# A perceiver block on eight cores: column-tiled projections, attended halves, the output by feature halves, and reciprocals spread by two small DMAs

## Chip, cores and metric

One Trainium2 chip, 8 cores, one program on all of them (core c has batch c // 2 and owns 32 of that batch's 64 tokens). The metric is the device time of the slowest core in microseconds, without compilation or the host's part.

## What is computed

x is (4, 64, 256), the context (4, 1024, 256). Three blocks follow one another: cross-attention (16 heads of 64) to the context, self-attention (16 heads of 16) with a relative bias, and a causal attention with a mixture of 8 experts. Cut to what the change touches:

```python
x = x + xattn(layernorm(x), ctx)
# xattn: q = xn @ Wq; k = ctx @ Wk; v = ctx @ Wv, 16 heads of 64
#   out = softmax(q k^T / 8) v, heads side by side, then out @ Wo + bo
x = x + attn(layernorm(x), Wq, Wk, Wv, rel_bias, gamma, beta)
#   q = x @ Wq.T, k = x @ Wk.T, v = x @ Wv.T, 16 heads of 16
x = x + ffn(layernorm(x), ...)     # q, k, v again, then top-2 of 8 experts
```

## The kernel before

Every engine's program is written out by hand in one order; semaphores join them, and each engine works strictly in that order. TensorE, `pe`, is called PE in the rows, VectorE DVE, ScalarE ACT, GpSimd POOL; SyncE (SP) issues all the DMAs. PSUM is three tensors of banks of 512 fp32: A (4 banks), B (2) and C (2).

**Cross-attention.** Keys and values are never formed. The 16 heads go as 8 pairs, two groups of 4 (`NPAIR`, `NG`, `RT`). `queries(u)` (L373) makes the queries of a pair, 128 features by 64 tokens, with the whole 128-column slice of Wq as the stationary tile, two k halves accumulated in C bank 0. `absorb(u)` (L385) multiplies them by WkT; ScalarE and VectorE split the result into `qp_hi` and `qp_lo` (`split_query`). `scores(p, h)` (L401) takes three fp32r products per k against the transposed context, then VectorE takes the row maximum, ScalarE the exponentials with their row sums (`exponentials`), `turn(p)` (L428) transposes them on TensorE, and ScalarE and VectorE split the transposes into `PT_hi` and `PT_lo` (`turned`, L732 and its like on VectorE). `attend(g, k, js)` (L441) accumulates, over 8 context tiles and three products each, attended context of 128 features by the group's 512 rows. ScalarE copies it out (`sums_out`), `heads_T` (L461) multiplies it by Wv with a 64-column tile per head, VectorE multiplies by the inverse row sums and writes `OT` (L925, L895), and `out_product(g)` (L477) multiplies by Wo, even pairs into partitions 0 to 63 of C bank 0, odd ones into 64 to 127.

**Inverse row sums.** They are born one per partition (`rowinv`, 128 x 8) and are wanted along the free dimension on all partitions of a head. VectorE takes the reciprocals and spreads them on a diagonal (`invdiag`, L888), TensorE multiplies by a block matrix of ones (`spread_inverses`, L454), ScalarE copies the product to `rinv`.

**Behind it.** VectorE adds the odd half and the residual `xb`, then the even half, to `x1` (L933, L934), takes statistics, waits for GpSimd's power of -0.5 (`rstd`, L1028), and normalises (L832). TensorE, in the meantime, issues 11 matmuls on zeros (`keep_warm`, L356), transposes xn, and `projections(s)` (L532) makes keys and queries of the self-attention, again with 128-column tiles; s = 0 and s = 1 are the two self-attentions. The experts' weights are loaded by SP in four sets of 4 MB, each behind a semaphore of TensorE's progress (`st_mm`, `av_mm`, `o_mm`), since they lie over buffers of the cross-attention.

The lines that set the order around the change:

```python
            turn(NPAIR - 1)
            attend(0, 1, range(JT // 2, JT))
            spread_inverses()
            attend(1, 0, range(JT // 2))
            heads_T(0, 0)
            heads_T(0, 1)
            attend(1, 0, range(JT // 2, JT))
            out_product(0)
            attend(1, 1, range(JT // 2))
            heads_T(1, 0)
            attend(1, 1, range(JT // 2, JT))
            heads_T(1, 1)
            out_product(1)
```

## Time and profile before

| | us |
|---|---|
| median of 3 runs | 127.85 (127.6 to 128.89) |
| the profiled execution | 128.69 |
| its span, slowest core (core 7) | 126.8 |
| spans of its cores 0 to 7 | 122.3, 123.6, 123.1, 122.8, 123.1, 124.4, 122.0, 126.8 |
| granted TensorE clock of cores 5 and 7 | 0.986, 0.985 (the others 0.997 to 1.000) |
| busy on core 7: PE, DVE, ACT, POOL | 115.6, 48.6, 34.7, 19.0 |

The span runs from the first to the last instruction of a core; the rest of the profiled time lies around it. PE's busy time includes the matmuls on zeros. A row of the trace gives start and length in us; successive matmuls overlap, so what one costs is read from the start of the next, or in the chain of waits, which shows only that part. A plain fp32 matmul is two entries in the trace (x8 is four matmuls of the program), a split-precision one (fp32r) and a transpose are one.

### The profile page before, as it was taken

Reading aid. Unit: us, or ns where it says so; the run is one execution under the profiler, and the core shown is the slowest. Engines: PE = TensorE matmul, PEld = TensorE weight load, DVE = VectorE, ACT = ScalarE, POOL = GpSimd, SP = SyncE. Lnnn points to the kernel's source line nnn. Section 1 sums busy time; section 2 is a strip of 40 time slices with the busy share of each in tenths; the row PEclk is TensorE's granted clock in tenths of the full one; section 3 lists DMA queues with packets and bytes.
Section 4 is the critical chain, followed back from the end, with each engine's and each line's share of the span. In section 5 each row is a group of like instructions: output and inputs, shape, how many; then the busy total and the mean of one; then the engine's idle time right before and its main releaser. Section 6 shows DMA issues by size and latency. Waiting matters only on the chain.

```text
span 126.8 us, 2102 instructions; the slowest of 8 cores (122.0 to 126.8 us)
## 1 busy us (share of the span) xinstructions
PE 115.6 (91%) x865; PEld 79.5 (63%) x865; DVE 48.6 (38%) x103; ACT 34.7 (27%) x75; POOL 19.0 (15%) x45
## 2 busy tenths in 40 slices
PE   5983599999999999999999998899999989999950
PEld 2251598988988888888776774376747522446510
DVE  0200904518596667064010003425742568420033
ACT  4001704247665566043302002004000400031300
POOL 6400000599700000000000000300130032000001
PEclk9999679999999999999999999999999999999999
DMA  1879999999600004989699942999999995000000
GB/s 24 115 189 357 367 307 180 260 282 421 266 31 0 0 5 150 233 354 429 207 362 300 408 212 83 274 398 328 295 259 295 388 419 248 10 0 0 5 0 10
DMA packets 4729, 26.85 MB, mean 212 GB/s; under 512 B 712, under 2 KB 1968, under 8 KB 3312
## 3 DMA queue, kind: packets, MB, share of 16 engines
q1 hardware_dynamic: 4720, 26.72, 64.5%
q8 instruction: 7, 0.11, 0.4%
q14 instruction: 2, 0.02, 0.0%
HBM read 26.68 MB, written 0.03 MB: 211 GB/s over the span
## 4 chain that ended last, share of the span: by engine, by line
PE 56%; issue 22%; DMA 8%; DVE 6%; POOL 3%; SPq 1%; ACT 1%; POOLq 0%; DVEq 0%
DMA ctxT_raw<-in_ctxT 8%; PE B L438 6%; PE A L410 5%; PE A L412 5%; PE A L411 5%; PE A L362 3%; PE A L364 3%; PE A L363 3%; PE C L363 3%; PE C L362 3%; PE C L364 3%; PE C L397 2%; PE C L381 2%; POOL rstd L1028 2%; PE C L484 2%
## 5 line engine op out<-in xcount | busy, mean ns | idle before, releaser
L359 PE MATMUL B<-warm 128*128 128x512 bf16 x58 | 16.9, 428 | 1.3 <-POOL warm L1039 1.3
L1028 POOL TENSOR_TENSOR rstd<-mv,pw 64x1 f32<-64x1 f32 (+1 forms) x6 | 3.3, 543 | 83.8 <-DVE mv L826 83.8
L879 DVE TENSOR_TENSOR PT_lo<-B,PT_hi 128x512 fp32r<-128x512 f32 x16 | 10.3, 683 | 6.5 <-ACT PT_hi L700 6.5
L869 DVE TENSOR_REDUCE negmax<-A 128x1 f32<-128x1024 f32 x8 | 9.8, 1221 | 7.3 <-PE A L412 7.3
L410 PE MATMUL A<-ctxT_hi,qp_hi 128*128 128x512 f32 x28 | 11.5, 412 | 0.0
L412 PE MATMUL A<-ctxT_hi,qp_lo 128*128 128x512 f32 x28 | 10.9, 391 | 0.0
L411 PE MATMUL A<-ctxT_lo,qp_hi 128*128 128x512 f32 x28 | 10.9, 391 | 0.0
L700 ACT ACTIVATE PT_hi<-B 128x512 fp32r<-128x512 f32 x16 | 8.7, 599 | 7.1 <-PE B L438 7.1
L359 PEld LDWEIGHTS B<-warm 128*128 128x128 bf16 x58 | 5.5, 108 | 8.0 <-issue 3.3
L729 ACT ACTIVATE X<-A,negmax 128x1024 f32<-128x1024 f32 x8 | 9.0, 1119 | 3.9 <-DVE negmax L869 3.9
L438 PE MATMUL B<-consts,X 128*128 128x128 f32 x64 | 8.3, 272 | 0.0
L438 PEld LDWEIGHTS B<-consts,X 128*128 128x128 f32 x64 | 7.4, 140 | 0.8
L634 PE MATMUL A<-W,xnT 128*32 128x512 f32 x64 | 7.5, 596 | 0.0
L653 PE MATMUL C<-W,hT 128*32 128x256 f32 x128 | 7.3, 380 | 0.0
L362 PE MATMUL A<-PT_hi,ctx_hi 128*128 128x512 f32 x16 | 7.0, 437 | 0.0
L362 PE MATMUL C<-PT_hi,ctx_hi 128*128 128x512 f32 x16 | 6.5, 405 | 0.0
L700 ACT ACTIVATE xnT<-B 128x128 f32<-128x128 f32 (+1 forms) x4 | 1.1, 264 | 19.5 <-PE B L369 19.5
L363 PE MATMUL A<-PT_lo,ctx_hi 128*128 128x512 f32 x16 | 6.3, 392 | 0.0
L364 PE MATMUL A<-PT_hi,ctx_lo 128*128 128x512 f32 x16 | 6.3, 392 | 0.0
L364 PE MATMUL C<-PT_hi,ctx_lo 128*128 128x512 f32 x16 | 6.2, 390 | 0.0
L363 PE MATMUL C<-PT_lo,ctx_hi 128*128 128x512 f32 x16 | 6.2, 390 | 0.0
L424 PE MATMUL A<-ctxT_hi,qp_hi 128*128 128x256 f32 x8 | 3.1, 386 | 3.4 <-DVE qp_lo L861 3.4
(151 smaller groups left out, 178.2 us busy)
## 6 DMA issues: line engine op xcount, KB each, us to landing
W<-in_W SPq DMA_DIRECT2D x8, 2048.0 KB, 15.1
self_w<-in_self_w SPq DMA_DIRECT2D x1, 1536.0 KB, 24.2
ctx_raw<-in_ctx SPq DMA_DIRECT2D x2, 512.0 KB, 15.2
Wv<-in_Wv SPq DMA_DIRECT2D x1, 1024.0 KB, 19.2
Wo<-in_Wo SPq DMA_DIRECT2D x1, 1024.0 KB, 21.0
b1bc<-in_b SPq DMA_DIRECT2D x8, 128.0 KB, 15.3
Wq<-in_Wq SPq DMA_DIRECT2D x2, 256.0 KB, 8.0
WkT<-in_WkT SPq DMA_DIRECT2D x2, 256.0 KB, 8.5
```

What stands on the lines that cost most here:

```text
L359: mm(free, warm[:, 0:P], warm[:, 0:free.shape[1]], start=True, stop=True)
L362: mm(dst, l_hi, r_hi, start=start, stop=False)
L363: mm(dst, l_hi, r_lo, start=False, stop=False)
L364: return mm(dst, l_lo, r_hi, start=False, stop=stop)
L410: mm(dst, qp_hi[:, p, k, :], ctxT_hi[:, h, k, :], start=(k == 0), stop=False)
L411: mm(dst, qp_hi[:, p, k, :], ctxT_lo[:, h, k, :], start=False, stop=False)
L412: last = mm(dst, qp_lo[:, p, k, :], ctxT_hi[:, h, k, :], start=False, stop=(k == KD - 1))
L438: last = nc.tensor.transpose(B[:, b, i * P:(i + 1) * P], X[:, p % XR, j * P:(j + 1) * P], ident)
L700: return nc.scalar.activation(dst, src, ACT.Copy, scale=scale)
L729: nc.scalar.activation(X[:, p % XR, :], score_banks(p).rearrange("p b n -> p (b n)"), ACT.Exp, bias=negmax[:, p:p + 1], accum_out=rowsum[: ...
L869: nc.vector.tensor_reduce(out=negmax[:, p:p + 1], in_=score_banks(p).rearrange("p b n -> p (b n)"), axis=AX_X, op=ALU.max, negate=True).th ...
L879: nc.vector.tensor_tensor(PT_lo[g][:, w, r, :], B[:, b, :].rearrange("p (j n) -> p j n", n=P), f(PT_hi[g][:, w, r, :]), sub).then_inc(lo_o ...
```

## The change

- The query products of the cross-attention and the key and query products of both self-attentions are cut in two by output columns: twice the matmuls, each with a 64-column stationary tile and 64 partitions of output.
- `attend(1, 1)` is cut by rows into pairs 4, 5 (to A) and pairs 6, 7 (to C): 256 moving columns each. `heads_T(1, 1)` and the last output products are interleaved with them.
- `out_product` writes feature half 0 to partitions 0 to 63 of C bank 0 and half 1 to 64 to 127, accumulating over all pairs. The residual `xb` enters it by two matmuls with the identity (`out_start`).
- VectorE takes statistics of the two halves straight from PSUM and aggregates them; x1 is copied out by ScalarE (half 0) and VectorE (half 1), beside GpSimd's power.
- The matrix way of spreading the reciprocals goes. VectorE's reciprocal comes one pair earlier; ScalarE stores `rowinv` transposed to DRAM with two DMAs (`store_inverses`) and, after the copies of pair 6 (`turned(NPAIR - 2)`), waits for them and loads them back, broadcast over 64 partitions each (`load_inverses`).
- 8 instead of 11 matmuls on zeros before the first self-attention; SP waits for one more `av_mm` before W2.

```diff
-            sp.wait_ge(av_mm, NG * KD)
+            sp.wait_ge(av_mm, NG * KD + 1)
...
                 for p in QUERY_UNITS[u]:
                     for k in range(KD):
-                        last = mm(QUERY_BANK[:, p * NQ:(p + 1) * NQ], Wq[:, p // RT, k, (p % RT) * P:(p % RT + 1) * P],
-                                  xnT[:, k, :], start=(k == 0), stop=(k == KD - 1))
+                        for c in range(2):
+                            w = slice((p % RT) * P + c * DH, (p % RT) * P + (c + 1) * DH)
+                            last = mm(QUERY_BANK[c * DH:(c + 1) * DH, p * NQ:(p + 1) * NQ], Wq[:, p // RT, k, w],
+                                      xnT[:, k, :], start=(k == 0), stop=(k == KD - 1), skip_group_check=True)
...
+            def attend(g, k, js, half=None):
+
+                pairs = slice(0, RT) if half is None else slice(half * RT // 2, (half + 1) * RT // 2)
...
-                    last = passes3(ATTENDED[g][:, k, :], ctx_hi[:, j, k * P:(k + 1) * P], ctx_lo[:, j, k * P:(k + 1) * P],
-                                   PT_hi[g][:, j, :, :], PT_lo[g][:, j, :, :], j == 0, j == JT - 1)
+                    last = passes3(attended(g, k, half), ctx_hi[:, j, k * P:(k + 1) * P], ctx_lo[:, j, k * P:(k + 1) * P],
+                                   PT_hi[g][:, j, pairs, :], PT_lo[g][:, j, pairs, :], j == 0, j == JT - 1)
                 if js[-1] == JT - 1:
                     last.then_inc(av_mm, 1)
...
-            def spread_inverses():
-
-                pe.wait_ge(blocks_ok, 3)
-                pe.wait_ge(diag_ok, 1)
-                pe.wait_ge(lo_ok, 2 * NPAIR)
-                mm(INVERSE_BANK, same_head[:, :], invdiag[:, :, :], start=True, stop=True).then_inc(rb_mm, 1)
-
-            def heads_T(g, k):
+            def heads_T(g, k, rs=range(RT)):
...
-                for r in range(RT):
+                for r in rs:
...
+            def out_start():
+
+                pe.wait_ge(xb_ok, 1)
+                for d in range(KD):
+                    mm(OUT_HALF[d], ident64[:, :], xb[:, d * P:(d + 1) * P], start=True, stop=False,
+                       skip_group_check=True)
+
+            def out_product(pairs, ready):
+
+                pe.wait_ge(ot_ok, ready)
+                if pairs[0] == 0:
                     pe.wait_ge(in_Wo, 16)
-                for r in range(RT):
-                    pair = g * RT + r
-                    if r % 2 == 0:
-                        pe.wait_ge(ot_ok, (1, 2 + r // 2)[g])
-                    last = mm((OUT_EVEN, OUT_ODD)[pair % 2], OT[:, pair, :], Wo[:, pair, :], start=(pair < 2),
-                              stop=(pair >= NPAIR - 2), skip_group_check=True)
-                if g == NG - 1:
+                for pair in pairs:
+                    for d in range(KD):
+                        last = mm(OUT_HALF[d], OT[:, pair, :], Wo[:, pair, d * P:(d + 1) * P], start=False,
+                                  stop=(pair == NPAIR - 1), skip_group_check=True)
+                if pairs[-1] == NPAIR - 1:
                     last.then_inc(wo_mm, 1)
...
-            spread_inverses()
             attend(1, 0, range(JT // 2))
             heads_T(0, 0)
             heads_T(0, 1)
             attend(1, 0, range(JT // 2, JT))
-            out_product(0)
-            attend(1, 1, range(JT // 2))
+            attend(1, 1, range(JT // 2), 0)
+            out_start()
+            out_product(range(RT), 1)
             heads_T(1, 0)
-            attend(1, 1, range(JT // 2, JT))
-            heads_T(1, 1)
-            out_product(1)
+            attend(1, 1, range(JT // 2, JT), 0)
+            attend(1, 1, range(JT // 2), 1)
+            heads_T(1, 1, range(RT // 2))
+            attend(1, 1, range(JT // 2, JT), 1)
+            out_product(range(RT, RT + 2), 2)
+            heads_T(1, 1, range(RT // 2, RT))
+            out_product(range(RT + 2, NPAIR), 3)
...
-                            last = mm(dst[:, c * n:(c + 1) * n], self_w[:, s, i, k, c * P:(c + 1) * P], xnT[:, k, 0:n],
-                                      start=(k == 0), stop=(k == KD - 1))
+                            for h in range(2):
+                                w = slice(c * P + h * NQ, c * P + (h + 1) * NQ)
+                                last = mm(dst[h * NQ:(h + 1) * NQ, c * n:(c + 1) * n], self_w[:, s, i, k, w],
+                                          xnT[:, k, 0:n], start=(k == 0), stop=(k == KD - 1), skip_group_check=True)
...
-                keep_warm((11, 15)[s], B[:, 1, :])
+                keep_warm((8, 15)[s], B[:, 1, :])
...
+            def store_inverses():
+
+                act.wait_ge(rowinv_ok, 1)
+                for c in range(2):
+                    act.dma_start(inverses[c].rearrange("p q -> q p"), rowinv[c * NQ:(c + 1) * NQ, :],
+                                  allow_slow_non_contiguous=True).then_inc(inverses_out, 16)
+
+            def load_inverses():
+
+                act.wait_ge(inverses_out, 32)
+                for c in range(2):
+                    act.dma_start(rinv[c * DH:(c + 1) * DH, :, :].rearrange("p g n -> p (g n)"),
+                                  inverses[c].rearrange("p q -> (p q)").partition_broadcast(DH)).then_inc(in_rinv, 16)
...
+            store_inverses()
             sums_out(0, 0)
             turned(NPAIR - 2)
+            load_inverses()
             turned(NPAIR - 1)
             sums_out(0, 1)
-            act.wait_ge(rb_mm, 1)
-            copy(rinv[:, :, :].rearrange("p g n -> p (g n)"), INVERSE_BANK).then_inc(rinv_ok, 1)
             sums_out(1, 0)
-            sums_out(1, 1)
+            for half in range(2):
+                act.wait_ge(av_mm, NG * KD + half)
+                copy(UT[:, 1, 1, half * ROWS // 2:(half + 1) * ROWS // 2], attended(1, 1, half)).then_inc(ut_a, 1)
+            act.wait_ge(mv_ok, 2)
+            copy(x1[:, 0:P], OUT_HALF[0]).then_inc(x1_ok, 1)
...
             def inverse_sums():
 
                 dve.wait_ge(exp_ok, NPAIR)
-                dve.wait_ge(mask_ok, 1)
                 nc.vector.reciprocal(rowinv[:, :], rowsum[:, :]).then_inc(rowinv_ok, 1)
-                dve.wait_ge(rowinv_ok, 1)
-                nc.vector.tensor_tensor(invdiag[:, :, :], bc(diag_mask[:, :], 1, NPAIR), bc(rowinv[:, :], 2, NQ),
-                                        ALU.mult).then_inc(diag_ok, 1)
...
+            inverse_sums()
             turned(NPAIR - 2)
-            inverse_sums()
             turned(NPAIR - 1)
-            dve.wait_ge(rinv_ok, 1)
+            dve.wait_ge(in_rinv, 32)
...
-            dve.wait_ge(xb_ok, 1)
-            link(nc.vector.tensor_tensor(x1[:, :], OUT_ODD, xb[:, :], ALU.add))
-            link(nc.vector.tensor_tensor(x1[:, :], OUT_EVEN, x1[:, :], ALU.add))
-            dve.sem_inc(x1_ok, 1)
-            statistics(x1[:, :])
+            for d in range(KD):
+                link(nc.vector.bn_stats(stats[:, 6 * d:6 * (d + 1)], OUT_HALF[d]))
+            nc.vector.bn_aggr(mv[:, 0:2], stats[:, 0:15]).then_inc(mv_ok, 1)
+            norms[0] += 1
+            nc.vector.tensor_copy(x1[:, P:D], OUT_HALF[1]).then_inc(x1_ok, 1)
+            dve.wait_ge(x1_ok, 2)
             centred(x1[:, :], xn[:, :]).then_inc(xn_ok, 1)
```

Where it moves instructions. TensorE in the first part of the scores, from scores(1, 1) over the queries of the last four pairs to scores(2, 0). Before:

```order
L410 MATMUL A<-ctxT_hi,qp_hi 128x512
L411 MATMUL A<-ctxT_lo,qp_hi 128x512
L412 MATMUL A<-ctxT_hi,qp_lo 128x512
L397 MATMUL C<-Qblk,WkT 128x128 x4
L381 MATMUL C<-xnT,Wq 128x64 x8
L410 MATMUL A<-ctxT_hi,qp_hi 128x512
L411 MATMUL A<-ctxT_lo,qp_hi 128x512
```

and of the change:

```order
L411 MATMUL A<-ctxT_hi,qp_hi 128x512
L412 MATMUL A<-ctxT_lo,qp_hi 128x512
L413 MATMUL A<-ctxT_hi,qp_lo 128x512
L398 MATMUL C<-Qblk,WkT 128x128 x4
L382 MATMUL C<-xnT,Wq 64x64 x16
L411 MATMUL A<-ctxT_hi,qp_hi 128x512
L412 MATMUL A<-ctxT_lo,qp_hi 128x512
```

Only the queries between the score products differ: 16 matmuls with a 64-column tile, where 8 with 128 stood; the 4 of absorb(2) stay ahead of them.

TensorE in the middle of the output stage; UT is the attended context, OT the scaled heads. Before, from the end of attend(1, 0) through out_product(0):

```order
L363 MATMUL A<-PT_lo,ctx_hi 128x512
L364 MATMUL A<-PT_hi,ctx_lo 128x512
L484 MATMUL C<-Wo,OT 64x256 [waits ot_ok,in_Wo]
L484 MATMUL C<-Wo,OT 64x256
L484 MATMUL C<-Wo,OT 64x256 [waits ot_ok]
L484 MATMUL C<-Wo,OT 64x256
L362 MATMUL A<-PT_hi,ctx_hi 128x512 [waits ctx_lo_ok,lo_ok]
L363 MATMUL A<-PT_lo,ctx_hi 128x512
```

and of the change, from the end of attend(1, 1)'s first half to the matmuls behind heads_T(1, 0):

```order
L361 MATMUL A<-PT_hi,ctx_hi 128x256
L362 MATMUL A<-PT_lo,ctx_hi 128x256
L363 MATMUL A<-PT_hi,ctx_lo 128x256
L476 MATMUL C<-xb,ident 64x128 [waits xb_ok]
L476 MATMUL C<-xb,ident 64x128
L486 MATMUL C<-Wo,OT 64x128 [waits in_Wo,ot_ok]
L486 MATMUL C<-Wo,OT 64x128 x7
L465 MATMUL A<-UT,Wv 64x64 [waits ut_a]
L465 MATMUL A<-UT,Wv 64x64 x3
L465 MATMUL A<-UT,Wv 64x64 [waits ut_a]
L465 MATMUL A<-UT,Wv 64x64 x3
L361 MATMUL A<-PT_hi,ctx_hi 128x256
```

The residual's two identity products, the output product and heads_T(1, 0) now stand behind one another, and the attended matmuls behind them have 256 columns.

TensorE at the end of the cross-attention. Before:

```order
L364 MATMUL A<-PT_hi,ctx_lo 128x512
L470 MATMUL A<-UT,Wv 64x64 [waits ut_a]
L470 MATMUL A<-UT,Wv 64x64 x3
L470 MATMUL A<-UT,Wv 64x64 [waits ut_a]
L470 MATMUL A<-UT,Wv 64x64 x3
L484 MATMUL C<-Wo,OT 64x256 [waits ot_ok]
L484 MATMUL C<-Wo,OT 64x256
L484 MATMUL C<-Wo,OT 64x256 [waits ot_ok]
L484 MATMUL C<-Wo,OT 64x256
L359 MATMUL B<-warm 128x512 x11
L369 MATMUL B<-ident,xn 128x64 [waits xn_ok]
```

and of the change:

```order
L363 MATMUL C<-PT_hi,ctx_lo 128x256
L486 MATMUL C<-Wo,OT 64x128 [waits ot_ok]
L486 MATMUL C<-Wo,OT 64x128 x3
L465 MATMUL A<-UT,Wv 64x64 [waits ut_a]
L465 MATMUL A<-UT,Wv 64x64 x3
L486 MATMUL C<-Wo,OT 64x128 [waits ot_ok]
L486 MATMUL C<-Wo,OT 64x128 x3
L358 MATMUL B<-warm 128x512 x8
L368 MATMUL B<-ident,xn 128x64 [waits xn_ok]
```

An output product of two pairs now stands ahead of the last heads, and half of those heads have gone ahead of the last attended matmuls.

ScalarE, from the last pair's exponentials to the normalisation. Before:

```order
L729 ACTIVATE X,rowsum<-A,negmax 128x1024
L700 ACTIVATE UT<-C 128x256 x2
L700 ACTIVATE PT_hi<-B 128x4x128 x4
L700 ACTIVATE UT<-C 128x256 x2
L700 ACTIVATE rinv<-B 128x512
L700 ACTIVATE UT<-A 128x256 x4
L700 ACTIVATE xnT<-B 128x128
```

and of the change:

```order
L737 ACTIVATE X,rowsum<-A,negmax 128x1024
L754 DMA inverses<-rowinv 64x8x1 x2
L708 ACTIVATE UT<-C 128x256 x2
L708 ACTIVATE PT_hi<-B 128x4x128 x2
L761 DMA rinv<-inverses 64x512 x2
L708 ACTIVATE PT_hi<-B 128x4x128 x2
L708 ACTIVATE UT<-C 128x256 x2
L708 ACTIVATE UT<-A 128x256 x3
L708 ACTIVATE UT<-C 128x256
L708 ACTIVATE x<-C 64x128
```

The four DMAs are ScalarE's first; the two loads stand between the copies of pair 6's and pair 7's transposes, behind a wait for both stores, and the copy of `rinv` is gone.

## Rows read from the trace of the kernel before

**Rows 1.** The page's first line

```profile
span 126.8 us, 2102 instructions; the slowest of 8 cores (122.0 to 126.8 us)
```

**Rows 2.** Timeline of PE on core 7 (start, length); windows (PEclk: granted clock)

```profile
13.95 0.58 PE L424 MATMUL A<-ctxT_hi,qp_hi 128*128 128x256 f32 x1 [3.40 <-DVE qp_lo L861]
...
14.00:15.00 1.00, 1.00 (x5) 1.00 (x6) 1.00 (x3) 0.89 (x3) 0.00 (x0) 0.50 1.04 398
```

**Rows 3.** Chain of waits (start, length), the query products

```profile
19.87 0.84 PE C L381 x8
...
23.04 1.73 PE C L381 x16
```

**Rows 4.** Chain of waits, one split matmul of 256 and of 512 columns

```profile
18.36 0.12 PE A L426
18.48 0.23 PE A L410
```

**Rows 5.** Chain of waits, output stage of the cross-attention

```profile
60.98 0.86 PE B L459 x2
...
64.60 1.08 PE B L470 x32
...
68.63 1.01 PE C L484 x8
...
72.63 0.61 PE A L470 x16
73.24 0.43 PE A L362
...
76.22 0.39 ACT UT L700
76.66 0.47 PE A L470 x8
...
77.50 1.11 PE C L484 x8
78.64 0.44 DVE x L933
...
80.96 0.42 DVE xn L832
```

**Rows 6.** Timeline of DVE, the aggregate

```profile
80.11 0.19 DVE L826 BATCH_NORM_AGGREGATE mv<-stats 64x2 f32<-64x9 f32 x1
```

**Rows 7.** Chain of waits, the first projections

```profile
82.29 1.00 PE C L541 x8
83.29 0.89 PE B L541 x8
```

**Rows 8.** Timelines of DVE and PE at scores(2, 0)

```profile
23.70 0.69 DVE L861 SCALAR_TENSOR_TENSOR qp_lo<-C,qp_hi 128x512 fp32r<-128x512 f32 x1 [2.25 <-ACT qp_hi L700]
...
24.58 0.48 PE L410 MATMUL A<-ctxT_hi,qp_hi 128*128 128x512 f32 x1
```

**Rows 9.** Timelines of ACT, DVE, SP; DMA queue from 47 to 62; the page's DMA issues

```profile
49.87 0.21 ACT L729 ACTIVATION_READ_ACCUMULATOR X<-A,negmax 128x1 f32 x1
...
57.84 1.09 ACT L700 ACTIVATE PT_hi<-B 128x512 fp32r<-128x512 f32 x2 [2.41 <-PE B L438]
...
58.47 1.29 DVE L879 TENSOR_TENSOR PT_lo<-B,PT_hi 128x512 fp32r<-128x512 f32 x2 [1.37 <-ACT PT_hi L700]
...
47.45 29.56 SPq L307 DMA_DIRECT2D W<-in_W  x6
...
77.43 4.49 SPq L307 DMA_DIRECT2D b1bc<-in_b  x8
...
q1 hardware_dynamic: 281, 4.19, 80.4%
...
out_x<-fin SPq DMA_DIRECT2D x1, 32.0 KB, 1.5
```

**Rows 10.** Timeline of DVE, an operation of 64x128

```profile
86.77 0.29 DVE L954 COPY Vblk<-C 64x128 f32<-64x128 f32 x1
```

More of the change, by code:

```diff
@@ L90, in perceiver_block @@
         vec = sb(ctx, "vec", [NQ, len(VECS), D])
-        stats = sb(ctx, "stats", [NQ, 9])
+        stats = sb(ctx, "stats", [NQ, 15])
         mv = sb(ctx, "mv", [NQ, 2])
@@ L100, in perceiver_block @@
         rowinv = sb(ctx, "rowinv", [P, NPAIR])
-        invdiag = sb(ctx, "invdiag", [P, NPAIR, NQ])
         rinv = sb(ctx, "rinv", [P, NG, RT * NQ])
+        inverses = nc.dram_tensor("inverses", (2, NPAIR, NQ), F32, kind="Internal").ap()
         OT = sb(ctx, "OT", [P, NPAIR, NQ])
@@ L178, in perceiver_block @@
         in_b1 = sem("in_b1")
+        inverses_out = sem("inverses_out")
+        in_rinv = sem("in_rinv")
         in_W1 = [[sem(f"in_W1_{s}_{h}") for h in range(2)] for s in range(NSET)]
@@ L296, in heads_bank, with attended @@
             return A[:, 2 + half, 0:2 * NQ]
+        def attended(g, k, half):
+            if half is None:
+                return ATTENDED[g][:, k, :]
+            return (A, C)[half][:, 1, 0:ROWS // 2]
         def queries_of(s):
@@ L439, in turn @@
                     last.then_inc(pt_mm, 1)
-            def attend(g, k, js):
+            def attend(g, k, js, half=None):
+                pairs = slice(0, RT) if half is None else slice(half * RT // 2, (half + 1) * RT // 2)
                 if js[0] == 0:
@@ L475, in heads_T @@
                         last.then_inc(o_mm, 1)
-            def out_product(g):
-                if g == 0:
-                    pe.wait_ge(in_Wo, 16)
-                for r in range(RT):
-                    pair = g * RT + r
-                    if r % 2 == 0:
-                        pe.wait_ge(ot_ok, (1, 2 + r // 2)[g])
-                    last = mm((OUT_EVEN, OUT_ODD)[pair % 2], OT[:, pair, :], Wo[:, pair, :], start=(pair < 2),
-                              stop=(pair >= NPAIR - 2), skip_group_check=True)
-                if g == NG - 1:
+            def out_start():
[6 more added lines that the diff above has]
+                if pairs[0] == 0:
+                    pe.wait_ge(in_Wo, 16)
+                for pair in pairs:
[3 more added lines that the diff above has]
+                if pairs[-1] == NPAIR - 1:
                     last.then_inc(wo_mm, 1)
@@ L824, in statistics @@
                     dve.wait_ge(epsilon_ok, 2)
-                link(nc.vector.bn_stats(stats[0:n, 0:6], src))
-                nc.vector.bn_aggr(mv[0:n, 0:2], stats[0:n, 0:9]).then_inc(mv_ok, 1)
+                link(nc.vector.bn_stats(stats[0:n, 6:12], src))
+                nc.vector.bn_aggr(mv[0:n, 0:2], stats[0:n, 6:15]).then_inc(mv_ok, 1)
                 norms[0] += 1
@@ L1040, in _ @@
             nc.gpsimd.memset(pw[:, :], -0.5).then_inc(power_ok, 1)
[L1041 to L1042 removed]
+            nc.gpsimd.memset(stats[:, 12:14], 0.0).then_inc(epsilon_ok, 1)
+            nc.gpsimd.memset(stats[:, 14:15], EPS * D).then_inc(epsilon_ok, 1)
             nc.gpsimd.memset(ident64[:, :], 0.0).then_inc(ident64_ok, 1)
@@ L1049, in _ @@
             inverse_deviation(NQ)
-            nc.gpsimd.memset(same_head[:, :], 0.0).then_inc(blocks_ok, 1)
-            pool.wait_ge(blocks_ok, 1)
-            for c in range(2):
-                nc.gpsimd.memset(same_head[c * DH:(c + 1) * DH, c * DH:(c + 1) * DH], 1.0).then_inc(blocks_ok, 1)
-                pool.wait_ge(blocks_ok, c + 2)
             nc.gpsimd.memset(Vblk[:, :, :, :], 0.0).then_inc(vblk_zero, 1)
@@ L1061, in _ @@
                 split_ctx(j)
-            pool.wait_ge(in_consts, 16)
-            nc.gpsimd.tensor_tensor(diag_mask[:, :], ident[:, 0:NQ], ident[:, NQ:P], ALU.add).then_inc(mask_ok, 1)
             pool.wait_ge(in_vec, 16)
@@ L1066, in _ @@
             inverse_deviation(NQ)
-            pool.wait_ge(x1_ok, 1)
+            pool.wait_ge(x1_ok, 2)
             pool.wait_ge(xn_ok, 2)
```

13 lines of the change are left out of this document (1 added, 12 removed).

## Prediction

> **What bounds the kernel now.** I read the page first: one core of eight sets the time, and it is 4.8 us behind the quickest [rows 1]. All cores run the same program, so the question is where that core lost its time, and the timeline of TensorE answers: it stood still for 3.40 us before its first score matmul, waiting for the context to land and to be split, and the stretch after that ran at a granted clock of 0.50, that is at 1.2 GHz instead of 2.4 [rows 2]. Nothing in the change touches those context loads. From there on, the chain of waits is one unbroken run of TensorE rows up to the end of the cross-attention; ScalarE and VectorE work beside it. So until 76 us the time is the sum of TensorE's rows, and what VectorE or ScalarE do costs nothing unless it comes late. After that the chain goes from engine to engine, one operation at a time (ScalarE copy, heads, VectorE scale, output product, residual, statistics, deviation, normalisation) [rows 5, 6], and there every operation counts in full. The two projections after it are TensorE again [rows 7].
>
> **What a matmul row costs here.** The prices are from core 7 at full clock. An fp32 matmul runs as two passes, and the rows count passes. A pass with a 128-column stationary tile and 64 moving columns costs (1.73 - 0.84)/8 = 0.111 us [rows 3]. A pass with a 64-column tile and 64 moving columns costs (1.08 - 0.61)/16 = 0.029 us, and a block of such passes carries 0.61 - 16 x 0.029 = 0.14 us of its own and makes the next matmul 0.43 - 0.23 = 0.20 us longer, so 0.34 us per block [rows 4, 5]. With 256 moving columns it is (1.01 - 0.14)/8 = 0.109 us a pass [rows 5]; 128 columns do not occur with a 64-column tile: the bounds are 0.029 and 0.109, and I take the straight line between them, 0.055. A split-precision matmul of 256 columns takes 0.12 us, one of 512 columns 0.23 [rows 4].
>
> **The change part by part** (negative is time won).
>
> *Queries.* The block of 8 passes (0.84) becomes 16 narrow ones, 0.61 + 0.20 = 0.81; the block of 16 (1.73) becomes 32, 1.08 + 0.20 = 1.28 [rows 3, 5]. On TensorE that wins 0.03 + 0.45. But the next scores also want qp_lo of the pair: VectorE ends it at 23.70 + 0.69 = 24.39 and the matmul starts at 24.58 [rows 8]. A release takes about 0.05 (76.22 + 0.39 to 76.66 [rows 5]), so the cover is 0.14, and qp_lo itself moves by the 0.03 only. I take -0.2, bounds 0 and -0.45. What is late next is qp_lo.
>
> *The spreading matmul L459* leaves the chain: -0.86 [rows 5]. What stood behind it, attend(1, 0), wants the last lo_ok, which VectorE gives at 58.47 + 1.29 = 59.76, 1.22 us before 60.98 [rows 5, 9]. So it is all won, as long as that lo_ok stays where it is. The reciprocal sits in idle time of VectorE once the last exponentials end at 50.08 [rows 9]. Its second operation, the diagonal blocks, and GpSimd's mask go and cost nothing now: they lie beside TensorE's run.
>
> *Attended halves.* 24 matmuls of 512 columns become 48 of 256: 48 x 0.12 - 24 x 0.23 = +0.24; the finer pitch in the row before (18.36 to 18.48) makes it +0.2, which I take.
>
> *Output stage, ahead of the last attend.* Before, out_product(0) costs 1.01 + 0.20 and heads_T(1, 0) 0.61 + 0.20, together 2.02. After, they stand behind one another in one block: 16 passes of 128 columns and 4 for the residual through the identity, 20 x 0.055 = 1.10, then 16 x 0.029 = 0.47, and one 0.34: 1.91. The identity matmuls use 64 rows, another tile shape, so up to one more 0.34; I take half: +0.06 in all. heads_T(1, 1) for two pairs is now a block of its own in the middle: 8 x 0.029 + 0.34 = +0.57.
>
> *The tail of the cross-attention.* Before, from the end of the last attend to VectorE's first residual add: 78.64 - 76.22 = 2.42 [rows 5]. After: the output product of two pairs hides ScalarE's copy (0.39 + 0.05): 8 x 0.055 + 0.14 = 0.58; heads and VectorE's scale 77.50 - 76.66 = 0.84 as before; and the last product, 78.64 - 77.50 = 1.14, has 8 passes of 128 columns instead of 256, 1.14 - 8 x 0.055 = 0.70. Sum 2.12, so -0.30.
>
> *Residual and statistics.* Before, first add to normalisation: 80.96 - 78.64 = 2.32 [rows 5, 6]. After, two half-width statistics (a 64x128 operation took 0.29 [rows 10], about 0.32 with its wait), the aggregate 0.19, then GpSimd's power as now, from 80.30 to 80.96: 0.66. In all 1.49. The two copies of x1, about 0.29 each on two engines, lie beside those 0.66. So -0.83. The warm-up matmuls behind it, 8 instead of 11, of at most 0.23 each [rows 4], end before xn is there, 1.49 + 0.42 us after the output product's end.
>
> *Projections.* 1.00 + 0.89 = 1.89 [rows 7] becomes 32 narrow passes, 1.08 + 0.20 = 1.28: -0.6 each and -1.2 for both; bounds -0.5 and -0.8 each. ScalarE's copy of the queries stays hidden by the two warm-up matmuls.
>
> *The DMAs.* Costed at nothing, and this is the step that could break. Before there was no transfer on ScalarE's queue. Two stores of 64 x 8 single elements go out at about 50.4; ScalarE issues each in about 0.56 (8 of SP's in 4.49 [rows 9]) and has nothing else to do until the first attended sums are ready. Then, after the copies of pair 6 (of 0 to 7), ScalarE waits for the stores before it issues two loads, and **behind that wait stands the copy of the last pair's transposes**, for which VectorE's lo_ok and attend(1, 0) wait. That copy began at 57.84 and can slip by the 1.22 us found above; less two issues, the stores must land by 57.84 + 1.22 - 1.12 = 57.9, that is 6.4 us after the second issue at 51.5. From both sides: out_x, 32 KB with nothing beside it, lands in 1.5 us [rows 9]; the other end is the next paragraph. I take hidden. The loads have until the output product at about 69 on this clock: hidden. W2's and b1's issues hang on TensorE's progress and move with their users.
>
> Sum: -0.2 - 0.86 + 0.2 + 0.06 + 0.57 - 0.30 - 0.83 - 1.2 = **-2.6 us**. Against the profiled execution, 128.69, that is 126.1; that execution lies 0.84 above the median of the three runs, 127.85, so on the median 125.3. I forecast **125.3**.
>
> **The rivals.**
>
> *The stores land late (slower).* The first set of W1 is issued from 47.45 on. From 47 to 62 the 16 engines are busy 80.4% of 15 us with 281 packets [rows 9], of which 256 are the set's rows of 16 KB, so about 15 x 0.804 x 16 / 256 = 0.75 us each, 16 to an engine; the set is in flight till about 61. The stores put 64 single elements on each engine. If an engine serves the two queues one for one, then only 6.4 / 0.75, 8 or 9 of 64, are done by 57.9; the rest waits for W1 to end and then takes at least out_x's 1.5. Landing at 62.5 is 4.6 us too late, and TensorE would stand for that long; the 3.40 us stand of [rows 2] was followed by half clock, and 3 us of that would cost another 1.5, by my estimate. Time: 125.3 + 4.6 + 1.5 = 131.4; from a landing at 57.9 on each microsecond costs one, and it turns slower than before at 60.5. For it: 4-byte elements, and a queue full of large rows. Against it: the engines are not full in those 15 us, and an engine need not take one packet of each queue in turn; the price hangs on both. Chance 0.2. The Trainium skill (DMA: Bandwidth & Descriptors, Rules for kernel authors) speaks against the change: a strided last dimension lowers to one descriptor per element. The same page (Queues, rings and completion order) has an engine drain a packet of some 9 to 17 descriptors before it switches; by that the 64 elements need about 4 turns of 0.75, an estimate from that page of 3 us, and would be hidden. The trace of before has no such transfer to judge it by.
>
> *The tile shapes cost more (about the same).* 128-column passes cost 0.07 and not 0.055, on 28 of them +0.4; each change of tile shape inside the output block and the tail costs a full 0.34, three places, +0.17 + 0.34 + 0.34 = +0.85; the queries win nothing, +0.2. The gain is then 2.6 - 1.45 = 1.15, the time 126.7. For it: no row has these shapes back to back. Chance 0.12.
>
> *Column tiles bring nothing in the projections*, because their two halves are held up by something other than the weight load; the change would not do what it says. Then 1.2 + 0.2 are gone: 126.7. Against it stands L470, the same form, at 0.029. Chance 0.05. The remaining 0.03 is for the unforeseen, a further core that starts late or at half clock.
>
> **How the numbers follow.** The likeliest case has 0.60; its own range is 124.2 to 126.4 (the bounds of the queries, the projections and the output block, and 0.5 for where the median falls). With the second and third rival and the mild end of the first, where the stores are only some microseconds late, 123.9 to 128.6 holds 8 in 10. A measurement of this kernel can tell about 1% from no change: 126.6 and 129.1 are the borders. Faster gets the likeliest case and a little of the middle rivals, 0.63; within 1% their rest and the mild end of the first, 0.16; slower 0.21.
>
> **What the new profile would show.** Queries 0.61 and 1.08 long, with the scores after the second released by qp_lo; no gap on TensorE before attend(1, 0); 256-column matmuls 0.12 apart; projections of 16 + 16 narrow passes in about 1.1 us; 1.5 us from the first half statistics to xn. ScalarE's copy of the last transposes released by TensorE says the stores were hidden; released by the DMA of inverses, with TensorE idle near 61, says the first rival. The prediction is wrong if that gap exists or if the output blocks take over 0.5 us more than worked out.

## The result and the profile after

The changed kernel takes 167.41 us (median of 6 runs, 164.17 to 176.26); the kernel before takes 128.37 beside it (127.37 to 129.62). In some executions, of either kernel, one die runs at a lower granted clock and the time is some per cent longer; the ratio, 1.291 with a 95% interval of 1.281 to 1.301, is of executions without that, and below the lowest time stands beside each median. The forecast was 125.3, its range ended at 128.6, and even the rival that ended on the slow side gave only 131.4.

From the page of the changed kernel, its slowest core, core 1 (the first line answers to [rows 1]):

```profile
span 166.5 us, 2305 instructions; the slowest of 8 cores (144.4 to 166.5 us)
...
PE   6669999999999700000000009999999999999980
...
PEclk9999999999999995555555555799999999999997
...
q10 hardware_dynamic: 1216, 0.27, 0.9%
```

TensorE's row of slices has one hole of ten slices, a quarter of the span, and the granted clock falls to 0.5 one slice into it. ScalarE's new queue, q10, holds 1216 packets, those of the stores and the loads, that kept the 16 DMA engines busy for 0.9% of the span. So it is not the amount that was moved. Who waits for whom is in the timelines of core 1, first ScalarE's (start, length, instruction, and in brackets the idle time before it and what ended that):

```profile
46.58 1.53 ACTq L754 DMA_DIRECT2D inverses<-rowinv  x2
...
96.84 1.34 ACTq L761 DMA_DIRECT2D rinv<-inverses  x2
98.22 1.09 ACT L708 ACTIVATE PT_hi<-B 128x512 fp32r<-128x512 f32 x2 [46.56 <-issue]
```

and VectorE's and TensorE's behind it:

```profile
98.86 1.29 DVE L905 TENSOR_TENSOR PT_lo<-B,PT_hi 128x512 fp32r<-128x512 f32 x2 [46.36 <-ACT PT_hi L708]
```

```profile
100.20 0.79 PE L361 MATMUL A<-PT_hi,ctx_hi 128*128 128x512 f32 x1 [42.99 <-DVE PT_lo L905]
```

The stores are out by 48.1 and ScalarE may issue the loads only at 96.84. Behind that wait stands the copy of the last pair's transposes, behind the copy VectorE's `lo_ok`, behind that `attend(1, 0)`: 42.99 us of idle TensorE. This is the chain that the prediction named and costed at nothing.

What the two queues did in that time (q1 is SP's with W1, q10 ScalarE's with the stores; packets, MB, busy share of the 16 engines), in the stretches 58 to 66 and 86 to 88 us:

```profile
q1 hardware_dynamic: 96, 1.47, 100.6%
q10 hardware_dynamic: 107, 0.00, 0.8%
```

```profile
q10 hardware_dynamic: 549, 0.00, 15.4%
q1 hardware_dynamic: 20, 0.10, 12.9%
```

While W1's 16 KB rows are on the engines, a store packet of 4 bytes goes for each of them, 107 beside 96 here and 111 beside 109 from 66 to 74. When the rows are through, 549 packets pass within 2 us. From 88 on there is no packet at all, and yet ScalarE is let go only at 96.84.

The cores differ. On core 4, the quickest with 144.4 us, the first set of W1 was nearly through before the second was in full flow, and from 58 to 62 most of the elements passed; the second row is ScalarE's:

```profile
q10 hardware_dynamic: 884, 0.00, 12.4%
```

```profile
67.35 1.34 ACTq L761 DMA_DIRECT2D rinv<-inverses  x2
```

TensorE stood for 14.90 us there. On core 2 too nearly all of them passed by 68, but the last 57 packets took until 88, beside the second set, and the loads were issued at 87.38. On the other six cores they are issued between 90.95 and 96.84.

The account against the profiled execution of before, by the same points of the program: up to the end of `attend(0, ...)` the new kernel is 3.8 us earlier (57.2 against 60.98; on this core the first score matmul starts at 11.73, not at 13.95, after an idle time of 1.58 us and not the 3.40 of [rows 2], and at full clock); 43.0 of stand, less the 0.86 of L459; then to the start of xn 21.85 against 80.96 - 61.84 = 19.12 [rows 5], that is +2.7: half clock costs 3.1, and the change itself takes 0.35 off (both below); from xn to the end 44.45 against 45.84, -1.4. Together 39.7, the difference of the spans.

```profile
46.00:57.00 11.00, 11.00 (x58) 9.14 (x56) 1.61 (x4) 1.95 (x6) 0.00 (x0) 1.00 1.03 216
57.00:98.00 41.00, 0.21 (x1) 0.00 (x0) 0.00 (x0) 0.00 (x0) 0.00 (x0) 0.56 0.71 140
98.00:106.00 8.00, 5.80 (x20) 4.18 (x21) 1.29 (x2) 1.64 (x4) 0.00 (x0) 0.50 0.11 34
```

(Columns: length; busy time of PE, PEld, DVE, ACT, POOL with instructions; granted clock; DMA share; GB/s.) Before the stand TensorE had full clock; after 43 us without work it started at 0.50, that is 1.2 GHz. The chain of waits prices it:

```profile
100.20 0.79 PE A L361
...
105.68 1.42 PE B L465 x32
```

The 12 attended matmuls take 5.48 us where the same kernel at full clock takes 2.76 (57.83 to 60.59, the version with the matrix back, whose rows stand further down), and the heads behind them 1.42 instead of 1.08: 3.1 in all.

### The profile page after: what moved, and what is told of

It is laid out like the page before. It is cut to its first block, busy times and chain, and to the rows that moved or that the text cites. A ratio compares the mean times of both kernels' runs of the same rounds, so it can differ in the third digit from the quotient of the medians.

```text
span 166.5 us, 2305 instructions; the slowest of 8 cores (144.4 to 166.5 us)
## 1 busy us (share of the span) xinstructions
PE 113.1 (68%) x968; PEld 78.7 (47%) x968; DVE 47.4 (28%) x102; ACT 34.4 (21%) x75; POOL 18.2 (11%) x41
## 3 DMA queue, kind: packets, MB, share of 16 engines
q10 hardware_dynamic: 1216, 0.27, 0.9%
## 4 chain that ended last, share of the span: by engine, by line
PE 35%; DMA 34%; issue 17%; DVE 6%; POOL 3%; ACT 2%; SPq 1%; ACTq 1%; POOLq 0%; DVEq 0%
DMA inverses<-rowinv 30%; DMA ctxT_raw<-in_ctxT 4%; PE A L411 4%; PE A L413 4%; PE A L412 4%; PE B L439 3%; PE A L361 3%; PE A L363 2%; PE A L362 2%; PE C L398 2%; PE C L486 1%; POOL rstd L1051 1%; PE B L358 1%; SPq L306 1%; ACT PT_hi L708 1%
## 5 line engine op out<-in xcount | busy, mean ns | idle before, releaser
L361 PE MATMUL A<-PT_hi,ctx_hi 128*128 128x512 f32 (+1 forms) x16 | 6.7, 420 | 43.0 <-DVE PT_lo L905 43.0
L361 PEld LDWEIGHTS A<-PT_hi,ctx_hi 128*128 128x128 f32 x16 | 3.5, 221 | 44.0 <-DVE PT_lo L905 43.4
L1051 POOL TENSOR_TENSOR rstd<-mv,pw 64x1 f32<-64x1 f32 (+1 forms) x6 | 3.3, 544 | 125.3 <-DVE mv L956 89.2
L358 PE MATMUL B<-warm 128*128 128x512 bf16 x55 | 15.3, 410 | 1.3 <-POOL warm L1062 1.3
L361 PE MATMUL C<-PT_hi,ctx_hi 128*128 128x512 f32 (+1 forms) x24 | 8.9, 369 | 0.0
L362 PE MATMUL C<-PT_lo,ctx_hi 128*128 128x512 f32 (+1 forms) x24 | 8.5, 354 | 0.0
L363 PE MATMUL C<-PT_hi,ctx_lo 128*128 128x512 f32 (+1 forms) x24 | 8.5, 354 | 0.0
L358 PEld LDWEIGHTS B<-warm 128*128 128x128 bf16 x55 | 4.8, 104 | 7.5 <-issue 2.8
L363 PE MATMUL A<-PT_hi,ctx_lo 128*128 128x512 f32 (+1 forms) x16 | 6.3, 396 | 0.0
L362 PE MATMUL A<-PT_lo,ctx_hi 128*128 128x512 f32 (+1 forms) x16 | 6.3, 396 | 0.0
L1059 POOL TENSOR_TENSOR ctx_lo<-ctx_raw,ctx_hi 128x256 fp32r<-128x256 f32 x8 | 5.9, 733 | 0.7
## 6 DMA issues: line engine op xcount, KB each, us to landing
Wv<-in_Wv SPq DMA_DIRECT2D x1, 1024.0 KB, 18.5
```

The lines of the kernel that those rows point to most:

```text
L358: mm(free, warm[:, 0:P], warm[:, 0:free.shape[1]], start=True, stop=True)
L361: mm(dst, l_hi, r_hi, start=start, stop=False)
L362: mm(dst, l_hi, r_lo, start=False, stop=False)
L363: return mm(dst, l_lo, r_hi, start=False, stop=stop)
```

## The experiments

The first question is whether the DMAs alone do it. **The matrix back**: the changed kernel with the spreading of before and no DMAs.

```diff
-            store_inverses()
...
-            load_inverses()
...
+            spread_inverses()
...
+            copy(rinv[:, :, :].rearrange("p g n -> p (g n)"), INVERSE_BANK).then_inc(rinv_ok, 1)
```

> The changed kernel with the old way of spreading the reciprocals (diagonal blocks, one matmul with a block matrix of ones) in place of the DMAs; everything else of the change stays. Theory 1 (the stores alone cost the time, because their single elements take turns with rows of W1): no stand of TensorE, and the other parts bring what the prediction gave them without the 0.86 of the spreading matmul, -1.7 us against the kernel before. Theory 2 (the scattered stores are slow by themselves): the same. Theory 3 (a part of the loss comes from the narrow tiles or halves): clearly less than 1.7 us won, or a loss.

Measured: 126.18 us (125.73 to 128.27), before 128.57 (lowest 127.66) beside it. **The DMAs alone**, in the kernel before, in place of its matmul L459:

> The kernel before with only the DMAs in place of the spreading matmul. Theories 1 and 2: TensorE stands for some 35 to 45 us before attend(1, 0) on most cores, 160 to 170 us in all, as in the changed kernel. Theory 3: well under 160.

Measured: 168.35 (168.02 and 168.69). So the stores, the wait for them and the loads carry the whole loss, and the rest of the change is about 2 us better than before, close to the -1.7 of its terms.

**W1 after the loads.** SP issues W1 only when the loads have landed, so nothing competes with the stores.

```diff
+            sp.wait_ge(in_rinv, 32)
             load_set(W1, "W1", 0, in_W1)
```

> The changed kernel, but SP issues the first set of W1 only when the broadcast reciprocals have landed, so that no row of W1 is on the engines beside the stores. Theory 1: the stores land in a few us (under 8 from their issue), TensorE does not stand, W1 is still there in time, and the whole change shows its worth: 2.6 us under the kernel before. Theory 2: the stores still need some 40 us, and the time stays at 160 or goes above, since W1 comes later too.

Measured: 146.2 (142.46 to 150.64). ScalarE on core 1, and the DMA view of 48 to 80 us:

```profile
49.24 1.33 ACTq L755 DMA_DIRECT2D inverses<-rowinv  x2
...
67.51 1.35 ACTq L762 DMA_DIRECT2D rinv<-inverses  x2
```

```profile
inverses<-rowinv ACTq DMA_DIRECT2D x2, 2.0 KB, 16.8
```

All store packets ran between 50.5 and 51.75 (the window's row):

```profile
q10 hardware_dynamic: 1056, 0.00, 38.6%
```

The expectation, that without W1 the stores land in less than 8 us, fell. The turns with W1 are gone, the packets are through 1.2 us after the issue ends, and then 15.8 us pass until the landing. There are two costs: the turns with W1's rows, and a tail between the last packet and the landing. On the eight cores the loads are issued 10.8 to 19.8 us after the start of the stores.

**Stores of long rows.** TensorE transposes `rowinv` and each store writes 8 rows of 256 B.

```diff
+            nc.tensor.transpose(A[0:NPAIR, 2, 0:P], rowinv[:, :], ident).then_inc(rowT_mm, 1)
...
+                copy(rowT[:, :], A[0:NPAIR, 2, 0:P]).then_inc(rowT_ok, 1)
...
-                    act.dma_start(inverses[c].rearrange("p q -> q p"), rowinv[c * NQ:(c + 1) * NQ, :],
...
+                    act.dma_start(inverses[c], rowT[:, c * NQ:(c + 1) * NQ]).then_inc(inverses_out, 16)
```

> The changed kernel, but TensorE transposes the reciprocals (one 128x8 transpose inside the first attend), ScalarE copies the 8x128 result out, and the two stores are 8 rows of 256 bytes each instead of 512 single elements each; W1 is issued as before. Theory 1: each engine has one or two packets of the stores, so they wait for one or two rows of 16 KB, land about 3 us after their issue and cost nothing: 2.5 us under the kernel before. Theory 2: the same. If the 9 us that passed in the changed kernel between the last store packet and the landing belong to any store beside W1, the stores land about 10 us after their issue and TensorE stands some 3 us.

Measured: 130.54 (127.7 to 143.06), before 128.57 (lowest 127.66): with the lowest times level, no faster than before. ScalarE and TensorE of its slowest core:

```profile
48.23 0.83 ACTq L762 DMA_DIRECT2D inverses<-rowT  x2
...
57.04 1.63 ACTq L768 DMA_DIRECT2D rinv<-inverses  x2
```

```profile
60.69 0.79 PE L364 MATMUL A<-PT_hi,ctx_hi 128*128 128x512 f32 x1 [2.83 <-DVE PT_lo L912]
```

The 32 packets run between 53 and 57, beside W1, and ScalarE is let go at 57.04, right at the last of them. There is no tail. What is left is the time beside W1: nothing of the stores runs in the 4 us after their issue. The stand is down from 43 to 2.83 us, but the place of the wait still costs that.

**Is the tail a matter of the number of elements?** With W1 held, first half of the elements (only one of the two stores; the second head's reciprocals are left out), then as many values in 128 rows of 32 B (the loads read them in another order, so the right order is left out). The edits, cut, beside W1's hold:

```diff
-                for c in range(2):
-                    act.dma_start(inverses[c].rearrange("p q -> q p"), rowinv[c * NQ:(c + 1) * NQ, :],
...
+                act.dma_start(inverses[0].rearrange("p q -> q p"), rowinv[0:NQ, :],
...
-                act.wait_ge(inverses_out, 32)
+                act.wait_ge(inverses_out, 16)
```

> As the kernel with W1 held, but only one of the two stores, 512 single elements instead of 1024; both loads read that half (this kernel leaves the second head's reciprocals out). Theory 1, cost per element: landing about 8 to 10 us after the issue instead of 16.8, and the time comes down by some 7 us from 142.5, to about 134 to 137. Theory 2, a fixed completion cost: landing stays near 16 us and the time within 2 us of 142.5.

Measured: 142.31 (one execution), against a lowest of 142.46 with all elements. From store to load 15.1 us on core 1 and 8.3 to 18.5 on the others; the mean of the eight is 12.9, with all elements 15.6 (10.8 to 19.8). Half the elements save 2.7 us on the mean and nothing in the time, so a cost per element, theory 1 of this run, does not explain the tail.

```diff
-        inverses = nc.dram_tensor("inverses", (2, NPAIR, NQ), F32, kind="Internal").ap()
+        inverses = nc.dram_tensor("inverses", (2, NQ, NPAIR), F32, kind="Internal").ap()
...
-                    act.dma_start(inverses[c].rearrange("p q -> q p"), rowinv[c * NQ:(c + 1) * NQ, :],
...
+                    act.dma_start(inverses[c], rowinv[c * NQ:(c + 1) * NQ, :]).then_inc(inverses_out, 16)
```

> The changed kernel with SP's W1 held until the loads have landed, and the DRAM tensor laid out partition by partition, so that the two stores write 128 rows of 32 B instead of 1024 single elements (the loads then read the reciprocals in another order: this kernel leaves their right order out). Theory 1, the number of 4-byte writes sets how late the stores land (with W1 held their packets were through 2 us after the issue, yet landing took 16.8 us): landing within 5 us of the issue, ScalarE's wait hides, W1 is issued by about 58 instead of 71, and the time is 126 to 129 us. Theory 2, a completed store costs some 8 to 16 us whatever its shape: landing after 9 to 17 us, ScalarE's copy of the last pair late by 3 to 10 us, 131 to 142 us.

Measured: 130.4 (one execution). The stores had landed when ScalarE came to the wait, 4.3 us after the issue, and the DMA view has them landed 1.7 us after it, on every core:

```profile
46.07 1.13 ACTq L755 DMA_DIRECT2D inverses<-rowinv  x2
50.39 0.47 ACTq L761 DMA_DIRECT2D rinv<-inverses  x1
```

```profile
inverses<-rowinv ACTq DMA_DIRECT2D x2, 2.0 KB, 1.7
```

TensorE doesn't stand there. The time is 1.4 above the range that was expected, because W1 is held: SP issues it from 54.92 on, b1, queued behind it, lands 25.5 us after its issue instead of the 15.3 of before, VectorE waits 6.1 us for it and TensorE 3.2 for the hidden units. A part of the time of the runs with W1 held is this, not the stores.

**Is it the 4 bytes, or where they go?** Still 1024 single elements, but each to a 64-byte line of its own, W1 held again; the loads read as many bytes of Wv, so the reciprocals are left out.

```diff
-        inverses = nc.dram_tensor("inverses", (2, NPAIR, NQ), F32, kind="Internal").ap()
+        inverses = nc.dram_tensor("inverses", (2, NQ, NPAIR, 16), F32, kind="Internal").ap()
...
-                    act.dma_start(inverses[c].rearrange("p q -> q p"), rowinv[c * NQ:(c + 1) * NQ, :],
+                    act.dma_start(inverses[c, :, :, 0], rowinv[c * NQ:(c + 1) * NQ, :],
```

> The changed kernel with W1 held until the loads have landed, and each of the 1024 elements stored to a 64-byte line of its own; the loads read as many bytes of Wv instead (this kernel leaves the reciprocals themselves out). Theory 1, the stores are slow because 4-byte elements of one line come from different partitions and engines: landing within 5 us of the issue as the 32 B rows did (they were there before ScalarE asked, 4.3 us after the issue), no stand of TensorE, time about 130 us as there. Theory 2, a 4-byte write is slow to complete wherever it goes: landing 8 to 18 us after the issue as with the dense elements, 138 to 147 us.

Measured: 130.54 (129.88 to 133.37). Core 7, its timeline and its DMA view (core 3 counts 1056 packets of the stores, as before):

```profile
45.11 1.26 ACTq L755 DMA_DIRECT2D inverses<-rowinv  x2
49.43 0.55 ACTq L762 DMA_DIRECT2D rinv<-in_Wv  x1
```

```profile
inverses<-rowinv ACTq DMA_DIRECT2D x2, 2.0 KB, 2.4
```

On seven of the eight cores the loads follow 4.3 us after the stores, as soon as ScalarE gets to them, on the eighth 5.7; they land 2.4 to 4.3 us after their issue, where the dense ones took 9.2 to 18.9. The tail is gone with as many packets of as few bytes. So it belongs to where the elements of the change go: in the transposed tensor, 16 neighbours in one 64-byte stretch come from 16 partitions. That neighbours hold each other up there is my reading and not shown. The run also changed the order in DRAM (partition by partition and no longer transposed), the stride from one element of a partition to its next (64 B and no longer 256) and the stretch that is written (64 KB and no longer 4), and the runs don't separate these.

**What the second set of W1 adds.** As the changed kernel, but SP issues W1's second set only when the loads have landed.

```diff
+            sp.wait_ge(in_rinv, 32)
             load_set(W1, "W1", 1, in_W1)
```

> The changed kernel, but SP issues W1's second set only when the loads have landed; the first set competes with the stores as before. Theory 1, both parts count (one element passes per 16 KB row, and the writes complete some 8 to 16 us after the last packet): the first set is through by about 62, the remaining 800 or so elements pass within 2 us of that, the stores land at 71 to 79, TensorE stands until 73 to 81 and the time is 143 to 152 us. Rival, the one-for-one turn alone sets it: landing at 63 to 65, about 133 to 136 us. Rival, the second set plays no part: landing at 92 to 97 as in the changed kernel, 163 us or more.

Measured: 147.22 (146.75 and 147.68). On the slowest core, and the packets from 64 to 72 us:

```profile
46.85 1.41 ACTq L755 DMA_DIRECT2D inverses<-rowinv  x2
...
76.03 1.34 ACTq L762 DMA_DIRECT2D rinv<-inverses  x2
```

```profile
q1 hardware_dynamic: 56, 0.66, 44.7%
q10 hardware_dynamic: 938, 0.00, 6.6%
```

The first set is in flight till about 67, with nearly one store packet per row (118 beside 154 from 50 to 64); nearly all of the other 938 go when it is through, the last before 72; ScalarE is let go at 76.03, and on the eight cores between 66.97 and 76.07. In the changed kernel it was 67.35 on core 4 and 87.38 to 96.84 on the others. So the second set adds some 21 us on core 1 (75.61 against 96.84) and nothing on core 4 (67.49 against 67.35), where the elements were through before it. SP issues it when TensorE has ended its last sums before the stand, so the stand doesn't hold it back, and the stores that are still waiting take turns with 256 more rows.

**The wait where nothing stands behind it.** The long rows, with the wait and the loads on SP, behind W1's first set (cut to the part that differs from the long rows above).

```diff
             load_set(W1, "W1", 0, in_W1)
+            sp.wait_ge(inverses_out, 32)
+            for c in range(2):
+                sp.dma_start(rinv[c * DH:(c + 1) * DH, :, :].rearrange("p g n -> p (g n)"),
+                              inverses[c].rearrange("p q -> (p q)").partition_broadcast(DH)).then_inc(in_rinv, 16)
...
-            load_inverses()
```

> Stores of 8 rows of 256 B per head (from a transpose on TensorE), and the wait for them with the two loads moved from ScalarE's queue to SP's, behind W1's first set, where nothing of the path stands behind it. Theory 1, the loss left in the row-store kernel (127.7 at best, TensorE standing 2.8 us before the second attended block) is the copy of the last transposes behind the wait: no stand there, the copy released by TensorE's transposes; the spreading matmul's 0.86 is won over the matrix version (126.18), the transpose costs about 0.3: 125.6 us, 125.0 to 126.3. Rival, the reciprocals then come too late for VectorE's scaling at about 66, since the loads queue behind W1's rows: VectorE idle at the first OT, released by the loads, 127 us or more.

Measured: 125.37 (123.98 to 126.14), before 128.94 (lowest 126.68) beside it. TensorE goes from one block to the next, and the transpose costs 0.11 in the chain:

```profile
49.89 0.11 PE A L526
...
59.73 0.23 PE C L370
59.96 0.23 PE A L368
```

VectorE and SP of the same core:

```profile
58.13 1.11 SPq L341 DMA_DIRECT2D rinv<-inverses  x2
```

```profile
64.53 0.42 DVE L951 TENSOR_TENSOR OT<-B,rinv 128x256 f32<-128x256 f32 x1 [5.78 <-DMA rinv<-inverses]
```

VectorE's first scaling starts at 64.53, when the loads have landed; the heads that it scales ended at 63.76, so the reciprocals come some 0.8 us late. The output product that needs the result starts only at 68.43, straight behind the residual's matmuls, and doesn't wait. It is the fastest version of this study. Its median leads the matrix version (126.18, measured at another time) by 0.8, its lowest time by 1.75.

**The other terms one by one**: the column tiles alone, the halves alone, and the spreading alone, each on the kernel before.

In these the time of the slowest core scatters by more than the terms are worth, since now one core and now another loses time. The span of the quickest core of each execution scatters less: over the 17 executions of before beside these runs its median is 121.8 us and its lowest 121.5, and in the two earlier series of before its median is 121.8 and 121.9.

> The kernel before with the column tiles alone (query products of the cross-attention, key and query products of both self-attentions). By the prediction's terms -0.2 and -1.2, so 1.4 us less than before, bounds 1.0 and 2.05. Rival, the narrow tiles are held up by something other than the weight load: within 0.4 us of before.

Measured: 128.34 (126.12 to 139.75), before 128.69 (lowest 126.54). The medians are 0.35 apart, inside the scatter. But the quickest core takes 119.8 to 120.4 us in the seven executions, median 120.0, and never less than 121.5 before: 1.8 less, within the bounds that were expected. The rival, within 0.4 us of before, fell.

> The changed kernel with the matrix spreading as before and without the column tiles: the attended halves, the output by feature halves, its residual and statistics remain. By the prediction's terms +0.2, +0.06, +0.57, -0.30 and -0.83: 0.3 us less than before (bounds -0.9 and +0.6). Rival, tile shapes back to back cost more: up to 0.9 more than before.

Measured: 127.92 (126.81 to 140.22), ratio 0.9996 (0.9913 to 1.0079): no difference that can be measured in the slowest core, as -0.3 would be. The quickest core has a median of 121.4, 0.4 less.

> The kernel before with the spreading alone changed: a transpose of the reciprocals on TensorE, two stores of 8 rows of 256 B, the wait and the loads on SP behind W1's first set. The matmul of 0.86 leaves, the transpose with its block costs about 0.3, the first scaling may come 0.4 late: 0.2 to 0.6 us less than before. Rival: its loads and the later W1 cost more than they give, no faster or slower than before.

Measured: 128.43 (126.28 to 141.91), before 128.69: inside the scatter again. The quickest core takes 120.4 to 121.3 us in the six executions, median 120.85, so some 0.9 less than before, more than the 0.2 to 0.6 that were expected. Spreading by DMA, done well, is worth about the matmul that it replaces.

## Why the prediction was wrong, point by point

The rows that the terms are held against come from the chain of waits of the version with the matrix back, core 3, with these stretches at full clock:

```profile
16.01 0.62 PE C L388 x16
16.63 0.43 PE A L417
...
18.22 0.91 PE C L404 x8
...
19.77 0.70 DVE qp_lo L887
...
20.52 0.50 PE A L417
```

```profile
57.83 0.23 PE A L367
...
60.59 1.08 PE B L478 x32
...
66.05 0.37 PE C L489 x4
66.42 1.02 PE C L499 x16
67.44 0.46 PE A L478 x16
...
74.99 0.30 DVE stats L959
75.32 0.31 DVE stats L959
...
76.60 0.42 DVE xn L858
...
77.93 0.61 PE C L563 x16
78.55 0.47 PE B L563 x16
79.02 0.54 PE B L364 x2
```

- **The step that failed is "The DMAs. Costed at nothing".** It took the stores to be landed by 57.9. In its place: loads issued at 96.84, TensorE idle for 42.99 us, and 3.1 more at half clock.
- **Its first rival had the place and the turns right** (a gap before `attend(1, 0)`, released through the copy behind the wait, one store packet for one row of W1, half clock behind it), and its size wrong by three terms. It counted one set of W1; the second joins, +21 us on core 1 (and nothing on core 4, where the rival's landing of 62.5 came nearest, at 67.35). It gave a row 0.75 us; from 46 to 86 us q1 has 539 packets, 40 x 16 / 539 = 1.19 us each. And it let the rest land 1.5 us after W1, from `out_x` [rows 9]; behind the last packet came 9 us here, 4 with the second set held and 15.8 with nothing beside it. Landing 62.5 became 96.8. I had priced the landing of 1024 scattered elements by a row of a dense transfer.
- **Chance and range.** One element per 4 bytes was the fact that made this the weakest step, and no row of before bounded it from above. The range took the mild end of the rival and left out the rest of it.
- The Trainium skill (DMA: Bandwidth & Descriptors, Queues, rings and completion order) has an engine drain a whole packet of one queue, typically 9 to 17 descriptors, before it turns to the next. By the estimate that the prediction made from it, the stores would have been hidden. The trace shows them go one for one with the rows, 107 beside 96; the measurement decides. Its rule on a strided last dimension (Rules for kernel authors) held: the 1024 elements are over 1000 packets (1056 in the run with W1 held).
- **Queries**: the first block 0.62 and a next matmul of 0.43, 1.05 against 0.84 + 0.29, so 0.1 won; the forecast overlooked that the matmul behind the wide block is longer too. Then qp_lo releases the scores (19.77 + 0.70, then 20.52), as said: from `absorb`'s start 20.52 - 18.22 = 2.30, where before it was 24.77 - 22.15 = 2.62, so 0.3 more. Together 0.4, where 0.2 was taken. The rows of before, beside [rows 3]:

```profile
20.70 0.29 PE A L410
...
22.15 0.89 PE C L397 x8
```

- **L459**: left the chain for nothing only where the DMAs are well placed: there TensorE passes from L370 to L368 without a gap, and the transpose costs 0.11 of the 0.86.
- **From the end of L459 to xn** the sum of the five terms was +0.2 + 0.06 + 0.57 - 0.30 - 0.83 = -0.30. In the version with the matrix it is 76.60 - 57.83 = 18.77 against 19.12: -0.35. The parts: the output block 0.37 + 1.02 + 0.46 = 1.85, where 1.10 + 0.47 + 0.34 = 1.91 was worked out; statistics to xn 76.60 - 74.99 = 1.61 and not 1.49, since the two halves took 0.66 and not 0.64, the aggregate 0.23 and not 0.19, and from its end to xn 0.72 and not 0.66 passed.
- **Projections**: 77.93 to 79.02 is 1.09, and the warm-up behind it 0.54 instead of 0.43: 1.20 against 1.89, -0.7 for one; -0.6 was forecast. From xn to the end the changed kernel is 1.4 shorter (-1.2 was forecast), and the column tiles alone take 1.8 off the quickest core (-1.4 was forecast).
- **Sum**: all terms but the DMAs and L459 gave -1.7; the version with the matrix has 126.18 against 128.57, -2.4, with a lowest of 125.73 against 127.66, -1.9, and on the quickest core 120.0 against 121.8, -1.8.

What stays open: what makes the tail, why it was 4, 9 and 15.8 us in three runs of the same stores, and so how the 43 us divide between turns and tail. Spaced elements beside the unheld W1 were not tried, nor rows of 32 B read in their own order by VectorE, which would need no transpose.

## What to carry to other kernels

A DMA with a wait behind it is never costed at nothing: count its packets per engine, look for the large rows that its packets will take turns with, and see what stands behind the wait in its queue. Write rows, even of 32 B, and not transposed single elements, and put the wait on a queue where nothing of the path stands behind it. With both done, the two small DMAs do no harm, and here they gain at most about the matmul of 0.86 us that they replace.

## What was new about the hardware

- A queue of 4-byte packets beside one of 16 KB rows went one for one, 107 beside 96 in 8 us, though it used 0.8% of the engines' time.
- Completion can come long after the last packet: 15.8 us for 1024 dense elements of one transposed tensor, with the engines idle. From issue to landing they took 9.2 to 18.9 us on the eight cores, as many with a 64-byte line each 2.4 to 4.3, and 128 rows of 32 B 1.7.
- ScalarE was let go 8.8 us after it began to issue stores of 8 rows of 256 B beside W1, and none of their packets shows in the first 4 us.
